# A fused attention and tree layer: TensorE's step reordered from 22 to 16 changes of matmul kind

### Which function is being tuned?

```python
def _layernorm(x, eps=1e-05):                    # over the last axis, no weights
    return (x - mean(x)) / sqrt(var(x) + eps)

def attn(x, w_qkv, w_o):                         # 16 heads of 8, causal
    Q, K, V = einsum('bsm,qhkm->qbhsk', x, w_qkv)
    probs = softmax(where(causal, Q @ K.T / sqrt(8), -inf))
    return (probs @ V as (b, s, 128)) @ w_o.T

def ffn(x, Wq, routers, leaf_keys, leaf_values, Wout_w, Wout_b):
    gate = sigmoid((x @ Wq.T) @ routers.T)       # 255 nodes of a tree of depth 8
    leaf_prob = products of g or 1 - g along each root-to-leaf path   # 256 leaves
    return (leaf_prob @ leaf_values) @ Wout_w.T + Wout_b

x = x + layernorm(attn(layernorm(x), w_qkv, w_o))       # x: (32, 256, 128) float32
x = x + layernorm(ffn(layernorm(x), ...))
```

### What does the change do?

TensorE's misc jobs get a place: M goes ahead of its slot, behind the previous slot's job; V goes between its slot's unit and PV; QK goes to the end of its slot, behind PV; the others stay in front. Behind a PV or another float32 job these need fewer passages between kinds (float32 matmul, transpose, bfloat16 matmul) in a step: 16, not 22. ScalarE and VectorE follow: ScalarE copies M's rows ahead of the previous slot's exponential, and V, `oraw` (one slot earlier), QK's first part and its middle part behind their slot's exponential. VectorE takes QK's rest behind its slot's maxima, LN3's statistics behind its slot's maxima, and `onorm` in front of them. No instruction is added or removed.

```diff
-T_ORAW = 60
+T_ORAW = 59
+AHEAD, FRONT, MIDDLE, END = range(4)
+PLACE = {J_M: AHEAD, J_V: MIDDLE, J_QK: END}
+def placed(st, slot, job, place):
+    return st.batch(slot, job) if PLACE.get(job, FRONT) == place else None
...
 TensorE, in each slot (misc_jobs holds the eleven jobs as they were, each under placed(...)):
-                    (the wait for the bank's reader, then all misc jobs)
+                    misc_jobs(st, slot, FRONT)
+                    if slot + 1 < SLOTS:
+                        misc_jobs(st, slot + 1, AHEAD)
                     for n in range(UNITS):
...
+                    misc_jobs(st, slot, MIDDLE)
                     for j in range(4):
                         b = st.batch(slot, T_PV[j])
...
+                    misc_jobs(st, slot, END)
```

```diff
 ScalarE, in each slot:
                     LN1_NORM, J_XT
-                    J_QK, T_QK_MID, J_V, J_M, T_ORAW
                     J_OT, J_Y, LN2_NORM, J_X1T, J_Z, J_LPT, J_RET, LN4_NORM
+                    b = st.batch(slot + 1, J_M) if slot + 1 < SLOTS else None
+                    if b:
+                        act.wait_ge(m_ps, b.count(1, 1))
+                        if b.has(2):
+                            act.wait_ge(mrows_in[b.two], b.turns_of(2, 32, 2))
+                        copy(mrows[b.two][:, :], m_view(slot + 1)).then_inc(mrows_ready, 1)
                     exponential of the slot's unit
+                    T_QK_MID, J_V, T_ORAW, J_QK
 VectorE, in each slot:
-                    T_QK_REST
                     T_QK_LOW, J_O (reciprocal)
-                    LN3 stats_of
                     tree levels 0, 2, 4, 6, 7
+                    J_O (onorm)
                     maxima of the slot's unit
+                    T_QK_REST
                     LN1 aggregate, T_MSPLIT
-                    J_O (onorm)
+                    LN3 stats_of
                     LN3 aggregate, tree levels 1, 3, 5
```

More of the change, by code:

```diff
@@ L526, in _ @@
                         copy(xT[b.two][:, :], misc[slot % MISC_BANKS][:, 0:256]).then_inc(xT_ready, 1)
[L527 to L537, removed]
                     if st.number == 1 and slot == T_QK_MID % SLOTS:
@@ L541, in _ @@
                         copy_fused()
[L542 to L565, removed]
                     b = st.batch(slot, J_OT)
@@ L630, in _ @@
                                                  scale=float(DK) ** -0.5).then_inc(exp_done, 1)
+                    b = st.batch(slot, T_QK_MID)
+                    if b:
+                        act.wait_ge(rest_ready, b.count(1, 1))
+                        copy(parts[b.two][:, 1::3, :], rest[b.two][:, :, :]).then_inc(mid_ready, 1)
+                    b = st.batch(slot, J_V)
+                    if b:
+                        act.wait_ge(v_ps, b.count(1, 1))
+                        if b.has(4):
+                            act.wait_ge(pv_ps, b.count(4, -12))
+                        else:
+                            act.wait_ge(buffers_set, 1)
+                        for ab in range(2):
+                            rows = slice(64 - 64 * ab, 128 - 64 * ab)
+                            last = copy(vaug[b.four][rows, :, :, 16 * ab:16 * ab + DK],
+                                        misc[slot % MISC_BANKS][rows, 0:256].rearrange("p (s h d) -> p s h d", s=STRIPS, d=DK))
+                        last.then_inc(v_ready, 1)
+                    b = st.batch(slot, T_ORAW)
+                    if b:
+                        act.wait_ge(pv_ps, b.count(4, 4))
+                        if b.has(2):
+                            act.wait_ge(o_ps, b.count(1, -1))
+                        copy(oraw[b.two][:, :], pvps[:, :]).then_inc(oraw_ready, 1)
+                    b = st.batch(slot, J_QK)
+                    if b:
+                        act.wait_ge(qk_ps, b.count(1, 1))
+                        if b.has(2):
+                            act.wait_ge(spilled[b.two], b.turns_of(2, 16, 2))
+                        copy(parts[b.two][:, 0::3, :], misc[slot % MISC_BANKS][:, :].rearrange("p (a n) -> p a n", a=2)
+                             ).then_inc(hi_ready, 1)
         @block.vector
@@ L712, in _ @@
                         stats_of(0, b, xin[b.eight])
[L713 to L721, removed]
                     b = st.batch(slot, T_QK_LOW)
@@ L737, in _ @@
                                               ).then_inc(rden_ready, 1)
[L738 to L741, removed]
                     for k in (0, 2, 4, 6, 7):
@@ L745, in _ @@
                             tree_level(b, k)
+                    b = st.batch(slot, J_O)
+                    if b:
+                        dve.wait_ge(rden_ready, b.count(1, 1))
+                        if b.has(2):
+                            dve.wait_ge(oT_ps, b.count(1, -1))
+                        nc.vector.tensor_tensor(onorm[b.two][:, :, :, :].rearrange("p t h d -> p (t h) d"),
+                                                misc[slot % MISC_BANKS][:, :].rearrange("p (h c) -> p h c", c=16)[:, :, 0:DK],
+                                                rden[b.two][:, :, :].broadcast_to([128, 2 * HEADS, DK]),
+                                                ALU.mult).then_inc(onorm_ready, 1)
                     for n in range(UNITS):
@@ L771, in _ @@
                                                         AX_X, ALU.max).then_inc(max_done, 1)
+                    b = st.batch(slot, T_QK_REST)
+                    if b:
+                        dve.wait_ge(hi_ready, b.count(1, 1))
+                        if b.has(2):
+                            dve.wait_ge(lo_ready, b.count(1, -1))
+                        nc.vector.tensor_tensor(rest[b.two][:, :, :],
+                                                misc[J_QK % MISC_BANKS][:, :].rearrange("p (a n) -> p a n", a=2),
+                                                parts[b.two][:, 0::3, :], ALU.subtract).then_inc(rest_ready, 1)
                     b = st.batch(slot, T_LN1_STATS)
@@ L791, in _ @@
                                                 ALU.subtract).then_inc(m_step, 1)
[L792 to L800, removed]
                     b = st.batch(slot, T_LN3_STATS)
                     if b:
+                        dve.wait_ge(x1_ready, b.count(1, 1))
+                        stats_of(2, b, x1[b.four])
                         aggregate(2, b)
@@ L892, in _, with misc_jobs @@
                          J_LPT: (lpT_ready, 1, 1), J_RET: (ret_ready, 1, 1)}
+            def misc_jobs(st, slot, place):
+                bank = misc[slot % MISC_BANKS]
+                if any(placed(st, slot, t, place) for t in MISC_JOBS):
+                    for before in range(slot - MISC_BANKS, slot - SLOTS - 1, -MISC_BANKS):
+                        t = next((t for t in MISC_JOBS if (t - before) % SLOTS == 0), None)
+                        b = t and st.batch(before, t)
+                        if b:
+                            read, per, plus = misc_read[t]
+                            pe.wait_ge(read, b.count(per, plus))
+                            break
+                b = placed(st, slot, J_XT, place)
+                if b:
+                    pe.wait_ge(xn_ready, b.count(2, 2))
+                    for t in range(2):
+                        last = nc.tensor.transpose(bank[:, 128 * t:128 * t + 128], xn[b.two][:, t, :], ident[:, :])
+                    last.then_inc(xT_ps, 1)
+                b = placed(st, slot, J_QK, place)
+                if b:
+                    if not b.has(1):
+                        pe.wait_ge(wqkv_copied, 3)
+                    pe.wait_ge(xT_ready, b.count(1, 1))
+                    for j in range(2):
+                        last = mm(bank[:, 256 * j:256 * j + 256], wqk[:, j, :], xT[b.two][:, :], True, True)
+                    last.then_inc(qk_ps, 1)
+                b = placed(st, slot, J_V, place)
+                if b:
+                    pe.wait_ge(xT_ready, b.count(1, 1))
+                    for strip in range(STRIPS):
+                        for ab in range(2):
+                            last = mm(bank[64 - 64 * ab:128 - 64 * ab, STRIP * strip:STRIP * strip + STRIP],
+                                      xT[b.two][:, STRIP * strip:STRIP * strip + STRIP],
+                                      wT[:, W_V, 64 * ab:64 * ab + 64], True, True)
+                    last.then_inc(v_ps, 1)
+                b = placed(st, slot, J_M, place)
+                if b:
+                    pe.wait_ge(m_step, b.count(4, 4))
+                    nc.tensor.transpose(m_view(slot), mparts[b.two][:, :, :].rearrange("p j m -> p (j m)"),
+                                        identb[:, :]).then_inc(m_ps, 1)
+                b = placed(st, slot, J_O, place)
+                if b:
+                    pe.wait_ge(oraw_ready, b.count(1, 1))
+                    for t in range(2):
+                        for half in range(2):
+                            last = nc.tensor.transpose(bank[:, 256 * t + 128 * half:256 * t + 128 * half + 128],
```

(100 more changed lines are left out.)

### What does the profiler show before the change?

One profiled execution on the slowest core, in us unless ns is written; L12 is line 12 of the kernel. 1 busy time (PEld: TensorE's weight loads), 2 busy tenths in 40 slices (PEclk: granted clock), 3 DMA queues, 4 the chain that ended last, 5 costly groups with the idle time before them and its releaser, 6 DMA issues.

```text
span 511.8 us, 23650 instructions
## 1 busy us (share of the span) xinstructions
PE 467.3 (91%) x9075; PEld 326.3 (64%) x9075; DVE 418.8 (82%) x1468; ACT 427.7 (84%) x1226; POOL 189.1 (37%) x414
## 2 busy tenths in 40 slices
PE   3577789999999999999999999999999999999952
PEld 2355456667776676767666767666667666766741
DVE  2676778899989989899989999989999889986332
ACT  2324778999999999999999999999999999988852
POOL 7331022443344433433434334443333434333341
PEclk9996999999999999999999999999999999999975
DMA  2433333333333344233333333343243333320000
GB/s 82 111 96 97 106 102 110 90 110 106 109 110 118 117 118 117 85 117 100 108 103 114 104 111 109 116 118 117 80 126 99 107 109 102 96 63 15 12 11 20
DMA packets 59874, 49.11 MB, mean 96 GB/s; under 512 B 11378, under 2 KB 53618, under 8 KB 59762
## 3 DMA queue, kind: packets, MB, share of 16 engines
q1 hardware_dynamic: 58192, 46.35, 31.0%
q0 software_dynamic: 576, 0.79, 0.7%
q10 hardware_dynamic: 994, 0.46, 0.3%
HBM read 30.02 MB, written 16.78 MB: 91 GB/s over the span
## 4 chain that ended last, share of the span: by engine, by line
PE 73%; DVE 8%; ACT 5%; issue 5%; POOL 3%; SPq 3%; DMA 1%; ACTq 1%; POOLq 0%; DVEq 0%
PE misc L812 25%; PE smax L812 18%; PE pvps L812 13%; PE sexp L812 5%; PE misc L953 2%; PE misc L915 2%; PE misc L945 2%; PE misc L969 2%; POOL rstd L410 2%; SPq L371 1%; SPq L367 1%; PE misc L982 1%; PE misc L983 1%; DMA qs<-spill 1%; POOL x L445 1%
## 5 line engine op out<-in xcount | busy, mean ns | idle before, releaser
L629 ACT ACTIVATE probs<-sexp 128x512 f32<-128x512 f32 x320 | 189.2, 596 | 3.9 <-PE sexp L812 3.4
L812 PE MATMUL smax<-kd,qs 48*64 48x256 bf16 (+3 forms) x2048 | 125.9, 233 | 0.0
L812 PE MATMUL sexp<-qs,kd 51*64 51x256 bf16 (+3 forms) x2048 | 123.2, 230 | 0.0
L757 DVE TENSOR_REDUCE mx<-smax 128x2 f32<-128x512 f32 x128 | 87.5, 686 | 13.7 <-PE smax L812 12.4
L812 PE MATMUL smax<-mask,identb 64*64 64x256 bf16 (+1 forms) x640 | 88.6, 274 | 9.6 <-DVE mx L765 2.8
L812 PE MATMUL pvps<-probs,vaug 128*32 128x256 f32 (+3 forms) x2048 | 96.1, 305 | 0.0
L410 POOL TENSOR_TENSOR rstd<-vare,neghalf 128x2 f32<-128x2 f32 x128 | 89.1, 696 | 10.0
L812 PE MATMUL sexp<-identb,mask 64*64 64x256 bf16 (+1 forms) x640 | 87.5, 269 | 0.5 <-ACT probs L629 0.5
L812 PEld LDWEIGHTS smax<-kd,qs 48*64 48x64 bf16 x2048 | 86.9, 109 | 0.3
L812 PEld LDWEIGHTS sexp<-qs,kd 51*64 51x64 bf16 x2048 | 85.8, 107 | 0.0
L762 DVE TENSOR_REDUCE mx<-smax 128x2 f32<-128x384 f32 x128 | 70.7, 552 | 7.0 <-PE smax L812 7.0
(11 more groups left out here) (111 smaller groups left out, 995.9 us busy)
## 6 DMA issues: line engine op xcount, KB each, us to landing
spill<-parts SPq DMA_DIRECT2D x32, 384.0 KB, 2.9
kd<-spill SPq DMA_DIRECT2D x64, 96.0 KB
qs<-spill SPq DMA_DIRECT2D x60, 96.0 KB
xin<-in_L_attn_x_dram SPq DMA_DIRECT2D x32, 128.0 KB, 2.5
kd<-spill SPq DMA_DIRECT2D x64, 64.0 KB
out_dram<-outb SPq DMA_DIRECT2D x32, 128.0 KB, 2.4
qs<-spill SPq DMA_DIRECT2D x60, 64.0 KB
kd<-spill SPq DMA_DIRECT2D x64, 32.0 KB
```

The lines of the kernel that those rows point to most:

```text
L629: nc.scalar.activation(probs[b.two][:, n, :], sexp[n % 2][:, :], ACT.Exp, scale=float(DK) ** -0.5).then_inc(exp_done, 1)
L757: nc.vector.tensor_reduce(mx[b.two][:, first:first + 2, 3], S.rearrange("p (h t) -> p h t", h=2), AX_X, ALU.max).then_inc(max_done, 1)
L812: return nc.tensor.matmul(dst, lhsT, rhs, start=start, stop=stop, skip_group_check=True)
```

### How long did it take before?

| quantity | value |
|---|---|
| time, median of 3 runs | 511.29 us (511.02 to 514.18) |
| the profiled execution's own time | 513.64 us |
| its span in the profile | 511.8 us |
| TensorE (PE) busy | 467.3 us, 91% |
| ScalarE (ACT) busy | 427.7 us, 84% |
| VectorE (DVE) busy | 418.8 us, 82% |
| GpSimd (POOL) busy | 189.1 us, 37% |
| share of the chain that ended last: PE, DVE, ACT, issue | 73%, 8%, 5%, 5% |
| mean granted TensorE clock | 0.971 of full speed |

### What did the forecast say?

Three engines were taken as nearly full, TensorE first in line. Passages saved less losses, with a little from LN3's statistics, gave 0.34 us x 32 steps = 11 us, so 511.3 - 11 = 500 us, range 491 to 509.

### Did it help?

New time over old: 1.0787, so slower.

The changed kernel takes 551.98 us (median of 4 runs, 551.62 to 553.72) against 511.25 us for the kernel before on the same chip: a ratio of 1.0787, 95% interval 1.0745 to 1.0829. It is slower by 40.7 us, or 1.27 us for each of the 32 batches.

The account below looks back on a forecast made before the run.

Parts of the forecast that it names:

- The price of a passage: TensorE: 0.1 us per passage between bfloat16 and float32; V and QK lose two each, M about one: 0.5 us per step.
- M's part: TensorE, M's transpose behind O's: about one passage between bfloat16 and float32 fewer, at 0.1 us each.
- who takes the gain away: ScalarE, 94% busy: 0.15 to 0.2 of 0.5 us lost to QK's first copy, M awaiting VectorE's split, and ScalarE's limit.
- The step on LN3's statistics: VectorE, statistics behind the maxima: removes its wait for x1, 10.5 us over 21 steps, and slightly shortens TensorE's waits for maxima.
- The way to the other side: Chain from QK to M starts 1 us later; TensorE stands 0.6 to 0.7 us before M, near 516 us; slower 0.11.

### Why was the prediction wrong?

The forecast was 500 us, 11 us faster. Measured were 552 us, 7.9% slower than before.

**The main cause.** VectorE's `rest` was put behind its slot's maxima, and QK, whose copy it needs, behind PV. `rest` reads QK from the PSUM bank that RET needs next, so TensorE stood 1.17 us before RET in the step shown, 30.5 us of idle time over the run, of which there was none before. With `rest` alone put back in front of the maxima the kernel took 524.1 us (1.022 of the kernel before, not 1.079). With RET in another bank and no instruction moved it took 528.6 us (1.031): this too shows that the bank was the gate, though here a collision of VectorE with GpSimd went as well, with about half of the gain by the lengths of the steps.

**The other 2.3 points** are V beside Y and LN3's statistics behind the maxima. With QK and its followers (its first copy, `rest` and the middle part) back the kernel took 1.023 of the kernel before, with V back as well 1.019, with the statistics back as well 1.024, and with both back 1.002. It looks as if each of the two hid the other, but the traces show that they add up. In many steps one operation of the tree takes 0.7 us instead of 0.16 while GpSimd sums the output. Counting only such steps, from the start of one `rest` to the next VectorE took 13.98 us with both back (13.99 in the kernel before, where such steps follow each other), 14.25 with V back and the statistics moved, 14.34 with the statistics back and V moved, and 14.62 with both moved: 0.27 and 0.36 us alone, 0.64 together. With both moved, though, 13 of the 24 steps from 100 to 480 us were free of the collision and took about 14.03 us, while with either one back 23 of 24 had it. Here are two steps of VectorE with both moved, of 14.03 and 14.62 us:

```profile
264.80 0.69 DVE L726 TENSOR_TENSOR rest<-misc,parts 128x512 f32<-128x512 f32 x1
...
271.14 0.16 DVE L710 SCALAR_TENSOR_TENSOR tree<-u,tree 128x8 f32<-128x8 f32 x1
...
278.83 0.69 DVE L726 TENSOR_TENSOR rest<-misc,parts 128x512 f32<-128x512 f32 x1
...
285.21 0.71 DVE L710 SCALAR_TENSOR_TENSOR tree<-u,tree 128x8 f32<-128x8 f32 x1
...
293.45 0.69 DVE L726 TENSOR_TENSOR rest<-misc,parts 128x512 f32<-128x512 f32 x1
```

V used to fill the time before a unit whose bank is still being reduced; placed behind that unit it comes after the wait, which was 0.92 us with the statistics back and 0.31 us with V back too. The statistics used to stand in the time in which VectorE waits for a unit (0.81 us idle without them); behind that maximum they come between it and `rest`.

**The price of a passage was about right in sum, not in its parts.** The step said: 0.1 us for each change between bfloat16 and float32, 0.5 us a step, 16 us in all. TensorE's busy time fell by 16.5 us. That it came so close is partly luck, as busy time moves without any change of TensorE's order too: with TensorE's whole order as before, and only VectorE's order of the statistics and `onorm` and the earlier `oraw` changed, it was 476.6 us, 9.3 us more than in the kernel before. From the start of O to the start of the second PV it took 1.52 us before and 1.26 after, by the timelines before and after:

```profile
259.03 0.60 PE L945 MATMUL misc<-ident,oraw 128*128 128x128 f32 x4
...
260.55 0.86 PE L812 MATMUL pvps<-probs,vaug 128*32 128x192 f32 x24
```

```profile
280.29 0.60 PE L946 MATMUL misc<-ident,oraw 128*128 128x128 f32 x4
...
281.55 0.86 PE L817 MATMUL pvps<-probs,vaug 128*32 128x192 f32 x24
```

That is M's part, 0.26 us where 0.1 was expected, though M is a bfloat16 transpose and its move saves no change between bfloat16 and float32: it saves the two between transpose and matmul. With M's place the only difference TensorE's busy time was 476.6 and 468.0 us, and the kernel took 1.0185 and 1.0191 of the kernel before. TensorE's work did become shorter, and it bought no time, because TensorE waited for VectorE instead.

**The step that failed: who takes the gain away.** The prediction said that ScalarE would become the limit and that only 0.15 to 0.2 us of the 0.5 would be lost, to a wait for QK's first copy, to M and to ScalarE itself. ScalarE became emptier instead (52.8 of 60 us, before 56.8), and in the step shown it took QK's first copy right behind `oraw`, without a wait. The new waits, ahead of RET and of the units, were 49.6 us, or 1.55 us for each batch, and nearly all of them were for VectorE. It was the partner that mattered, busy 54.9 of 60 us before: with two banks for `smax` and a chain of maximum, rest, low, maximum, split, maxima in a fixed order, it and TensorE can run only two units apart. Which bank each moved job shares with whom was not followed, and that was the 1.17 us.

**The step on LN3's statistics had the wrong sign.** It said that moving them takes away VectorE's wait for x1 (10.5 us over 21 steps). That wait lay inside a wait for the unit and cost next to nothing, here in TensorE's and VectorE's timelines before the change, where the unit's last matmuls end, as modelled, at 254.05 us and the statistics at 254.21:

```profile
253.78 0.27 PE L812 MATMUL smax<-kd,qs 48*64 48x256 bf16 x2
```

```profile
253.72 0.49 DVE L677 BATCH_NORM_STATS2 stats<-x 128x6 f32<-128x128 f32 x2 [0.37 <-POOL x L445]
254.16 0.69 DVE L757 TENSOR_REDUCE mx<-smax 128x2 f32<-128x512 f32 x1
```

Behind the maximum the same 0.5 us cost about 1.7 points when V was in its old place (1.019 against 1.002).

**The way to the other side** named the chain that begins at QK and ends at M, with 0.6 to 0.7 us a step and 516 us. The chain was the right one, but it had a chance of only 0.11, and it bit at other places: earlier, at RET, and again at a unit, with 1.55 us and not 0.6 to 0.7.

**What stays open.** The place of `onorm` and of M together cost nothing that can be measured (1.002 with only these and the earlier `oraw` left). Whether QK behind PV is worth anything once `rest`, V and the statistics are in their old places was not tried. Nor was the collision with GpSimd taken away by itself: why it comes in half of the steps with one order and in nearly all with another stays open.

### What carries over to other kernels?

Before work is moved on a nearly full engine, follow for each moved job the buffer that it frees or takes: who reads it last, where that reader stands in its own engine's order, and who needs the buffer next. An engine that is filled to 90% and hands over through two buffers is a partner in a cycle, not slack, and a wait that lies inside another wait costs nothing; work taken out of it has to go somewhere where it does. When undoing one part shows nothing, undo two, and compare steps of the same kind: here two costs that add up seemed to hide each other, because the number of collisions changed from order to order.

### What was not expected of the hardware?

A tree operation of VectorE over 128x8 elements took 0.16 us alone and 0.70 us when GpSimd's sum for the output ran at the same time (0.73 us), here the timelines of the two engines after the change:

```profile
282.78 0.70 DVE L710 SCALAR_TENSOR_TENSOR tree<-u,tree 128x8 f32<-128x8 f32 x1
```

```profile
282.73 0.73 POOL L466 TENSOR_TENSOR outb<-x,retn 128x256 f32<-128x256 f32 x1
```

Before the change this form took 356 ns on average, after it 530, and 160 with RET in another bank, so the order of the other engines decides how often the two meet. In a step before the change the sum met a maximum (GpSimd from 261.52 us, VectorE's maximum from 261.60), which took its usual 0.69 us. The Trainium skill, page "SBUF — State Buffer", section "Who interferes with whom", says that a VectorE instruction with two inputs in SBUF contends with a GpSimd instruction that reads SBUF. The trace agrees: the tree operation reads two tensors of SBUF and is held to the end of the sum, the maximum reads one tensor of PSUM and is not. Not every meeting costs VectorE its time: in that same step before the change the tree operation over 128x8 elements started at 261.53 us, 0.01 us behind the sum, and took 0.16 us, and it was the sum that took 0.76. By the averages the collisions grew by (530 - 356) ns x 32 = 5.6 us of VectorE's time. What they cost the kernel depends on what stands behind them: 14.62 - 14.03 = 0.59 us in a step with QK and its followers back.
